# The first stage of a four-layer residual kernel: M opened by identity times W0, and T1 to T4 taken out of PSUM

## The chip, the cores and the metric

The kernel runs on one core of one Trainium2 chip. TensorE (PE), VectorE (DVE), ScalarE (ACT), GpSimd (POOL) and SyncE (SP) each work through a queue of their own and wait for one another by semaphores. The metric is device time in microseconds; the kernel before takes 471.43 us, the median of three runs (471.41 to 471.56).

## The reference

x is 2 x 1024 x 256, fp32, and each of the two batches has eight conditioning values. Four residual layers follow one another:

```
x = x + x @ W_base.T + b_base + 2 * sum_e cond[b,e] * (x @ As[e].T) @ Bs[e].T
x = x + x @ (sum_g cond[b,g] * weight[g] * mask).T + bias
x = x + sum over the top 2 experts e: w_e * mlp_e(x)  + mlp_shared(x)   # gelu(gate)*up, then down; w = softmax of cond, normalised
x = x + (silu(x @ W_up[e].T + b_up[e]) * (x @ W_gate[e].T + b_gate[e])) @ W_down[e].T + b_down[e]   # e = argmax cond
```

The kernel works in fp32 accuracy: every operand of a large product is split in a high and a low part (fp32r), and three matmuls replace one.

## The kernel before

**Layers 1 and 2 are one matrix per batch.** With W0 = I + W_base + lora of the batch (rows are outputs) and W1 the masked mixture of the second layer, x2 = x M + b_eff with M = W0^T (W1^T + I) and b_eff = (W1 + I) b0 + b1. The first stage makes M for batch 0, then for batch 1: `w0(b)` builds lora + I in a PSUM bank, `w0_base` adds W_base for batch 0 by a matmul with the identity and ScalarE copies the bank to `w0i`; for batch 1 VectorE adds W_base in `w0_add`. The mixture of W1 is summed for batch 0 on VectorE (L958, L963) and for batch 1 on ScalarE and GpSimd (L498, L408). `w1t` transposes it, `w1_mask` multiplies by the transposed mask and adds the identity on the diagonal blocks. `m_product` makes M in a bank, `m_high` (ScalarE) and `m_low` (VectorE) split it. `be` makes (W1 + I) b0.

**Tokens.** `xt(b, c)` transposes a chunk of 512 tokens into two accumulator banks, `xt_high` and `xt_low` split them, `x2(b, c, m)` is six matmuls that write bank 2m+c, and `x2_out` adds b_eff and stores the block in `x_f`.

**Layers 3 and 4** run in 28 steps n of two halves. The gate and up products use seven Strassen-Winograd products (`m1` to `m7`, three matmuls each) of weight combinations with token combinations: B11, B21, B22 are blocks of x, T1 to T4 differences of blocks that `combine_t` makes. Each has a high part (`high_t`, ScalarE) and a low part (`low_t`, VectorE or GpSimd). GpSimd's `combine` and `low_*` and ScalarE's `high_*` prepare the weights of each step (`weights(n)`). Step 0 is interleaved by hand with the first two layers of batch 1.

**Order.** There is no scheduler: each engine's program is written out, and what stands behind a waiting instruction waits too. The router (softmax and top two of cond) is `router_1` and `router_2`, ten tiny VectorE instructions, needed first by the gates of step 0. PE's order in the first stage: mask transposes (L779), `w1t(0)` (L771), `w0_base` (L706), `xt(0,0)` (L724), `m_product(0)` (L734), `be(0)` (L743), `x2(0,0,0)` (L760), `w1t(1)`, `xt(0,1)`, three more `x2`, `m1(0)`, then `m_product(1)`.

## Time and profile before

| | |
|---|---|
| median of three runs | 471.43 us |
| profiled execution, its own time | 471.27 us |
| its span | 469.3 us |
| PE busy | 456.0 us, 97% |
| DVE busy | 367.1 us, 78% |
| ACT busy | 328.8 us, 70% |
| POOL busy | 309.2 us, 66% |

The times of the trace count from the start of the span, which is 1.97 us shorter than the execution's own time. In a timeline row the first number is the start, the second how long the group lasted; what stands in brackets is the idle time before it and who ended it. A plain fp32 matmul leaves two records (two passes), an fp32r matmul or a transpose one. Matmul records overlap, so the distance from one start to the next tells more than a record's length.

### The profile page before, as it was taken

What the parts mean: (1) busy time and instruction counts of PE and PEld (TensorE: products, weight loads), DVE (VectorE), ACT (ScalarE), POOL (GpSimd) and SP (SyncE); (2) the same over time, 40 slices, a digit from 0 to 9 for tenths busy, and PEclk for the clock granted to TensorE, in tenths of its full rate; (3) what the DMA queues carried; (4) which work ended last, traced back from release to release, by engine and by line L of the source; (5) the groups of instructions that cost most, each with busy time, mean ns of one, the idle gap of its engine ahead of it and who ended that gap; (6) DMA issues with size and microseconds to landing.
All of it is one profiled execution on the core that took longest, in us unless ns stands there. A gap on an engine that the chain in (4) does not pass through costs nothing.

```text
span 469.3 us, 6355 instructions
## 1 busy us (share of the span) xinstructions
PE 456.0 (97%) x2032; PEld 374.3 (80%) x2032; DVE 367.1 (78%) x464; ACT 328.8 (70%) x622; POOL 309.2 (66%) x305
## 2 busy tenths in 40 slices
PE   7889999999999999999999999999999999998995
PEld 6677888888888888888888888888888888785874
DVE  5997576888877676668868888777768787899876
ACT  6558566777777666776668777776667767887652
POOL 4768567667776677566676677666675676769710
PEclk9999999999999999999999999999999999999999
DMA  8910040165400754004031040220400000000043
GB/s 259 383 54 1 0 135 1 40 160 72 135 1 6 191 74 135 0 1 136 1 91 44 1 134 1 69 67 1 134 0 1 1 1 1 1 1 0 0 78 103
DMA packets 58976, 29.52 MB, mean 63 GB/s; under 512 B 40384, under 2 KB 53312, under 8 KB 58944
## 3 DMA queue, kind: packets, MB, share of 16 engines
q1 hardware_dynamic: 56320, 28.47, 21.9%
q10 hardware_dynamic: 2624, 0.66, 0.6%
q8 instruction: 16, 0.26, 0.2%
q14 instruction: 16, 0.13, 0.1%
HBM read 27.02 MB, written 2.10 MB: 62 GB/s over the span
## 4 chain that ended last, share of the span: by engine, by line
PE 86%; DVE 8%; issue 3%; DMA 1%; POOL 1%; ACT 0%; SPq 0%; DVEq 0%; POOLq 0%
PE bank L864 21%; PE bank L811 18%; PE bank L805 18%; PE bank L807 18%; PE bank L867 10%; PE bank L760 1%; DVE g_f L1099 1%; DMA l_nat<-in_L_cond_weight_dram 1%; DVE bank L963 1%; DVE h_lo L1106 1%; DVE t_lo L1057 1%; POOL t_lo L451 1%; DVE t_lo L1017 1%; PE bank L877 0%; DVE x_f L1034 0%
## 5 line engine op out<-in xcount | busy, mean ns | idle before, releaser
L811 PE MATMUL bank<-t_lo,gu_hi 128*128 128x512 f32 x392 | 152.9, 390 | 0.6 <-POOL t_lo L451 0.6
L805 PE MATMUL bank<-t_hi,gu_hi 128*128 128x512 f32 x392 | 153.0, 390 | 0.0
L807 PE MATMUL bank<-t_hi,gu_lo 128*128 128x512 f32 x392 | 152.5, 389 | 0.0
L1106 DVE TENSOR_TENSOR h_lo<-g_f,h_hi 128x512 fp32r<-128x512 f32 x112 | 113.5, 1014 | 36.5 <-ACT h_hi L602 36.4
L602 ACT ACTIVATE h_hi<-g_f 128x512 fp32r<-128x512 f32 x112 | 70.2, 630 | 44.6 <-DVE g_f L1094 33.8
L441 POOL TENSOR_TENSOR gu_lo<-s_f,gu_hi 128x512 fp32r<-128x512 f32 x56 | 75.0, 1340 | 23.2 <-ACT gu_hi L557 23.2
L864 PE MATMUL bank<-h_hi,dn_lo 128*128 128x512 f32 x224 | 87.8, 392 | 2.4 <-DVE h_lo L1106 2.4
L864 PE MATMUL bank<-h_hi,dn_hi 128*128 128x512 f32 x224 | 87.2, 389 | 0.0
L811 PEld LDWEIGHTS bank<-t_lo,gu_hi 128*128 128x128 f32 x392 | 73.6, 188 | 17.1 <-POOL t_lo L451 1.5
L805 PEld LDWEIGHTS bank<-t_hi,gu_hi 128*128 128x128 f32 x392 | 73.6, 188 | 15.9 <-DVE m_lo L1027 0.5
L807 PEld LDWEIGHTS bank<-t_hi,gu_lo 128*128 128x128 f32 x392 | 73.6, 188 | 15.1
L430 POOL TENSOR_TENSOR gu_lo<-raw_gu,gu_hi 128x256 fp32r<-128x256 f32 x56 | 45.9, 819 | 59.2 <-ACT gu_hi L548 59.1
L867 PE MATMUL bank<-h_lo,dn_hi 128*128 128x512 f32 x224 | 69.0, 389 | 0.0
L446 POOL TENSOR_TENSOR dn_lo<-raw_dn,dn_hi 128x512 fp32r<-128x512 f32 x28 | 36.3, 1298 | 43.2 <-ACT dn_hi L561 43.2
L1094 DVE SCALAR_TENSOR_TENSOR g_f<-g_f,w_pass,u_f 128x512 f32<-128x512 f32 x48 | 55.6, 1157 | 1.7
L864 PEld LDWEIGHTS bank<-h_hi,dn_lo 128*128 128x128 f32 x224 | 42.0, 188 | 13.4 <-DVE h_lo L1106 4.2
L867 PEld LDWEIGHTS bank<-h_lo,dn_hi 128*128 128x128 f32 x224 | 42.1, 188 | 8.8
L864 PEld LDWEIGHTS bank<-h_hi,dn_hi 128*128 128x128 f32 x224 | 42.1, 188 | 8.5
L572 ACT ACTIVATE u_f<-bank 128x512 f32<-128x512 f32 x56 | 33.2, 592 | 22.2 <-PE bank L811 22.0
L576 ACT ACTIVATE u_f<-bank 128x512 f32<-128x512 f32 x56 | 33.2, 593 | 17.6 <-PE bank L811 17.5
L1094 DVE SCALAR_TENSOR_TENSOR g_f<-g_f,w_pass,bank 128x512 f32<-128x512 f32 x48 | 35.5, 740 | 10.4 <-PE bank L811 10.2
L593 ACT ACTIVATE g_f<-bank 128x512 f32<-128x512 f32 x48 | 28.8, 599 | 18.8 <-PE bank L811 15.5
(117 smaller groups left out, 603.5 us busy)
## 6 DMA issues: line engine op xcount, KB each, us to landing
raw_gu<-n_L_cond_skill_gate_dram SPq DMA_DIRECT2D x8, 512.0 KB, 4.2
raw_gu<-in_L_cond_skill_up_dram SPq DMA_DIRECT2D x8, 512.0 KB, 5.6
raw_dn<-n_L_cond_skill_down_dram SPq DMA_DIRECT2D x8, 512.0 KB, 6.4
l_nat<-in_L_cond_weight_dram SPq DMA_DIRECT2D x8, 256.0 KB, 4.6
x_nat<-in_x_dram SPq DMA_DIRECT2D x4, 512.0 KB, 6.1
raw_dn<-_L_cond_shared_down_dram SPq DMA_DIRECT2D x4, 512.0 KB, 6.7
raw_gu<-_L_cond_shared_gate_dram SPq DMA_DIRECT2D x3, 512.0 KB, 4.2
raw_gu<-in_L_cond_shared_up_dram SPq DMA_DIRECT2D x3, 512.0 KB, 5.1
```

Source lines behind the costliest of these rows:

```text
L430: nc.gpsimd.tensor_tensor(gu_lo[:, n % 2, a, A11:A22, :], raw_gu[:, n // 2 % QPP, a, :, j * P:(j + 1) * P], gu_hi[:, n % 2, a, A11:A22, :] ...
L441: nc.gpsimd.tensor_tensor(gu_lo[:, n % 2, a, S1:, :], s_f[:, a, :, :], gu_hi[:, n % 2, a, S1:, :].bitcast(F32), ALU.subtract).then_inc(sc_ ...
L446: nc.gpsimd.tensor_tensor(dn_lo[:, n % 2, :, :], raw_down(n), dn_hi[:, n % 2, :, :].bitcast(F32), ALU.subtract).then_inc(dn_lo_ok, 1)
L572: nc.scalar.activation(u_f[:, j % 2, 0, :], b_ps[j % 2][:, :], ACT.Copy).then_inc(u2_cp, 1)
L602: nc.scalar.activation(h_hi[:, t, :], g_f[:, t, :], ACT.Copy).then_inc(hhi_ok, 1)
L805: nc.tensor.matmul(bank[:, :], gu_hi[:, n % 2, a, w, :], t_hi[b][:, t, :], start=start, stop=False, skip_group_check=True)
L807: nc.tensor.matmul(bank[:, :], gu_lo[:, n % 2, a, w, :], t_hi[b][:, t, :], start=False, stop=False, skip_group_check=True)
L811: nc.tensor.matmul(bank[:, :], gu_hi[:, n % 2, a, w, :], t_lo[b][:, t, :], start=False, stop=True, skip_group_check=True).then_inc(made, 1)
L864: nc.tensor.matmul(acc[2 * m + c][:, :], w[:, n % 2, u, m * P:(m + 1) * P], h_hi[:, t, :], start=first and w is dn_lo, stop=False, skip_gr ...
L867: mm = nc.tensor.matmul(acc[2 * m + c][:, :], dn_hi[:, n % 2, u, m * P:(m + 1) * P], h_lo[:, t, :], start=False, stop=(n == LAST[group] an ...
L1094: nc.vector.scalar_tensor_tensor(out=g_f[:, t, :], in0=g_f[:, t, :], scalar=w_pass[:, group, p:p + 1], in1=lin, op0=ALU.mult, op1=ALU.mult ...
L1106: nc.vector.tensor_tensor(h_lo[:, t, :], g_f[:, t, :], h_hi[:, t, :].bitcast(F32), ALU.subtract).then_inc(hlo_ok, 1)
```

## The change

**M of batch 0.** `w0_base` goes. The new `m_open` writes W0^T into M's bank with four matmuls w0i x identity, and `m_product(0)` adds W0^T W1^T on top, so `w1_mask(0)` adds no identity any more. VectorE adds the base weights for both batches (`w0_add(b)`), and ScalarE's copy of W0 goes. Since `be(0)` now gives W1 b0 alone, GpSimd makes b0 + b1 once (`b01_col`).

**Router.** `router_1` goes from ahead of `w1_mask(0)` to step 0, and `router_2` from ahead of the first `x2_out` to behind the four `xt_low` of batch 1.

**T1 to T4 of batch 0.** `combine_t0` reads one operand from the accumulator bank and adds b_eff in the same instruction.

**Order of PE, ACT and POOL.** `xt(0,1)` stands ahead of the first `x2`, `be(0)` behind `w1t(1)`; `m6(0)` ahead of `xt(1,0)` and `m7(0)` ahead of `xt(1,1)`, which now also wait for the T's, because these still read the banks.

```
@@ gpsimd
+            pool.wait_ge(s_b0, 16)
+            pool.wait_ge(s_b1, 16)
+            nc.gpsimd.tensor_tensor(b01_col[:, :], b0_col[:, :], b1_col[:, :], ALU.add).then_inc(b01_ok, 1)
...
             weights(0)
-            low_t(0, B21)
+            for i in (B21, T1, B22, T4):
+                low_t(0, i)
             low_s(0, 1)
-            for i in (B22, T1, T4):
-                low_t(0, i)
@@ scalar
-            for g in range(4, 7):
+            for g in range(4, 6):
                 scale_l1(g)
             act.wait_ge(maskt_tp, 1)
...
-            act.wait_ge(w0_mm, 1)
-            nc.scalar.activation(w0i[:, :, 0, :], w0_bank(0)[:, :].rearrange("p (k d) -> p k d", k=KD), ACT.Copy
-                                 ).then_inc(w0_ok, 1)
-            scale_l1(7)
+            for g in range(6, G):
+                scale_l1(g)
...
             xt_high(0, 0)
             m_high(0)
+            xt_high(0, 1)
             high_a1(0, 0)
             high_a22(0)
             high_s(0, 0)
-            xt_high(0, 1)
             high_a1(0, 1)
-            high_t(0, B11)
-            high_t(0, B21)
+            for i in (B11, B21):
+                high_t(0, i)
             high_s(0, 1)
+            for i in (T1, T2):
+                high_t(0, i)
             seed(0)
-            for i in (B22, T2, T3, T1):
+            for i in (T3, B22):
                 high_t(0, i)
...
                     copy_u2(0)
+                    high_t(0, T4)
                     nonlinear(0, 0)
                     m_high(1)
                     copy_u3(0)
-                    high_t(0, T4)
@@ tensor
-            def w0_base():
-                pe.wait_ge(s_wb, 16)
-                for k in range(KD):
-                    mm = nc.tensor.matmul(w0_bank(0)[:, k * D:(k + 1) * D], ident[:, :], wb[:, k, :],
...
+            def m_open():
+
+                pe.wait_ge(w0_ok, KD)
+                for k in range(KD):
+                    for cb in range(KD):
+                        nc.tensor.matmul(m_bank(0)[:, cb * D + k * P:cb * D + (k + 1) * P],
+                                         w0i[:, k, 0, cb * P:(cb + 1) * P], ident[:, :],
+                                         start=(k == 0 and cb == 0), stop=False, skip_group_check=True)
...
             w1t(0)
-            w0_base()
+            m_open()
             xt(0, 0)
-            pe.wait_ge(w0_ok, 1)
             m_product(0)
+            pe.wait_ge(w0_ok, B * KD)
+            xt(0, 1)
+            x2(0, 0, 0)
+            w1t(1)
             pe.wait_ge(s_b0, 16)
             be(0)
-            x2(0, 0, 0)
-            w1t(1)
-            pe.wait_ge(w0_ok1, KD)
-            xt(0, 1)
...
             m2(0)
+            m6(0)
             pe.wait_ge(x2_f, 2)
+            pe.wait_ge(t_ok[T4], 1)
             xt(1, 0)
-            m6(0)
+            m7(0)
             pe.wait_ge(x2_f, 4)
+            for i in (T1, T2, T3):
+                pe.wait_ge(t_ok[i], 1)
             xt(1, 1)
-            m7(0)
@@ vector
-            router_1()
+            w0_add(0)
             w1_mask(0)
+            w0_add(1)
...
+            def combine_t0(i):
...
+                if i == T1:
+                    m, c, out, other = 0, 1, t_f(0), x_block(0, 0, 0)
...
+                dve.wait_ge(x2_mm, c * KD + m + 1)
+                nc.vector.scalar_tensor_tensor(out=out, in0=acc[2 * m + c][:, :], scalar=b_eff[:, 0, m:m + 1],
+                                               in1=other, op0=ALU.add, op1=ALU.subtract).then_inc(t_ok[i], 1)
...
             xt_low(0, 0)
-            w0_add()
             m_low(0)
+            xt_low(0, 1)
+            w1_mask(1)
             b_add(0)
-            router_2()
             x2_out(0, 0, 0)
-            w1_mask(1)
-            xt_low(0, 1)
...
                     b_add(1)
+                    router_1()
                     m_low(1)
                     add_c22(0)
                     xt_low(1, 0)
                     xt_low(1, 1)
+                    router_2()
+                    dve.wait_ge(r_w, 3 + B)
```

PE from `w1t(0)` to the first `x2`, before:

```order
L771 MATMUL bank<-ident,w_nat 128x128 x4
L706 MATMUL bank<-wb,ident 128x256 x2
L724 MATMUL bank<-ident,x_nat 128x128 x8
L734 MATMUL bank<-w1it,w0i 128x256 x4
L743 MATMUL bank<-b_col,w1it 128x1 x4
L760 MATMUL bank<-t_hi,m_hi 128x512 x2
```

The same place of the changed kernel (L774 is `w1t`, L727 `m_open`, L718 `xt`, L737 `m_product`, L763 `x2`):

```order
L774 MATMUL bank<-ident,w_nat 128x128 x4
L727 MATMUL bank<-ident,w0i 128x128 x4
L718 MATMUL bank<-ident,x_nat 128x128 x8
L737 MATMUL bank<-w1it,w0i 128x256 x4
L718 MATMUL bank<-ident,x_nat 128x128 x8
L763 MATMUL bank<-t_hi,m_hi 128x512 x2
```

Two matmuls with 256 columns make way for four with 128, the second chunk's transposes come ahead of the first `x2`, and `be(0)` has moved behind it.

DVE from the last sum of W1 to the first block of x2, before:

```order
L963 SCALAR_TENSOR_TENSOR w_nat<-l_nat,cond_r,bank 128x512
L988 RECIPROCAL r_inv<-r_sum 128x2
L991 TENSOR_SCALAR top_p<-top_e,r_inv 128x2 x2
L994 TENSOR_TENSOR r_sum<-top_p 128x2
L980 TENSOR_TENSOR w1it<-bank,mask_t 128x256
L983 TENSOR_TENSOR w1it<-w1it,ident 128x128
L980 TENSOR_TENSOR w1it<-bank,mask_t 128x256
L983 TENSOR_TENSOR w1it<-w1it,ident 128x128
L1017 TENSOR_TENSOR t_lo<-bank,t_hi 128x512 x2
L972 TENSOR_TENSOR w0i<-bank,wb 128x256 x2
L1027 TENSOR_TENSOR m_lo<-bank,m_hi 128x512
```

The same place of the changed kernel (L977 is `w0_add`, L985 the mask, L1025 `xt_low`, L1038 `m_low`):

```order
L968 SCALAR_TENSOR_TENSOR w_nat<-l_nat,cond_r,bank 128x512
L977 TENSOR_TENSOR w0i<-bank,wb 128x256 x2
L985 TENSOR_TENSOR w1it<-bank,mask_t 128x256 x2
L977 TENSOR_TENSOR w0i<-bank,wb 128x256 x2
L1025 TENSOR_TENSOR t_lo<-bank,t_hi 128x512 x2
L1038 TENSOR_TENSOR m_lo<-bank,m_hi 128x512
L1025 TENSOR_TENSOR t_lo<-bank,t_hi 128x512 x2
```

Four router rows and two identity rows have gone from ahead of the mask's end, and two rows of `w0_add(0)` have come.

DVE at the start of step 0, before:

```order
L1023 TENSOR_TENSOR b_eff<-bank,b_col 128x2
L1027 TENSOR_TENSOR m_lo<-bank,m_hi 128x512
L1065 TENSOR_TENSOR g_f<-bank,u_f 128x512
L1017 TENSOR_TENSOR t_lo<-bank,t_hi 128x512 x4
L1072 TENSOR_TENSOR g_f<-bank,u_f 128x512
```

The same place of the changed kernel (L995 to L1001 is `router_1`, L1005 to L1014 `router_2`, L1094 and L1101 are `add_c22` and `add_c12`):

```order
L1033 TENSOR_TENSOR b_eff<-bank,b_col 128x2
L995 RECIPROCAL r_inv<-r_sum 128x2
L998 TENSOR_SCALAR top_p<-top_e,r_inv 128x2 x2
L1001 TENSOR_TENSOR r_sum<-top_p 128x2
L1038 TENSOR_TENSOR m_lo<-bank,m_hi 128x512
L1094 TENSOR_TENSOR g_f<-bank,u_f 128x512
L1025 TENSOR_TENSOR t_lo<-bank,t_hi 128x512 x4
L1005 RECIPROCAL r_inv<-r_sum 128x2
L1007 MEMSET w_pass 128x2
L1009 TENSOR_SCALAR w_raw<-top_p,r_inv 128x2 x2
L1012 TENSOR_SCALAR w_part<-w_raw 128x4
L1014 SCALAR_TENSOR_TENSOR w_pass<-w_raw,w_part 128x2x2
```

`router_1` now stands ahead of `m_low(1)`, and `router_2` ahead of the first `add_c12`.

## Rows read from the trace of the kernel before

**Rows 1.** The page: busy time, share of the span and instructions of each engine.

```profile
PE 456.0 (97%) x2032; PEld 374.3 (80%) x2032; DVE 367.1 (78%) x464; ACT 328.8 (70%) x622; POOL 309.2 (66%) x305
```

**Rows 2.** Waits of PE from 43 us on: us in total, times, longest.

```profile
PE bank L864 <- DVE h_lo L1106: 2.4, 4, 1.1
```

**Rows 3.** Windows: stretch, its length, then busy us (x instructions) of each engine.

```profile
11.30:28.10 16.80, 13.36 (x72) 10.55 (x73) 16.34 (x33) 9.35 (x18) 12.19 (x14) 1.00 0.89 314
28.10:49.30 21.20, 20.75 (x102) 16.86 (x102) 17.36 (x24) 15.01 (x29) 17.52 (x17) 1.00 0.01 2
```

**Rows 4.** Timeline of PE, 12 to 50 us: start, us, engine, line, what.

```profile
12.87 1.03 PE L706 MATMUL bank<-wb,ident 128*128 128x256 f32 x4
13.73 1.04 PE L724 MATMUL bank<-ident,x_nat 128*128 128x128 f32 x8
...
16.34 1.10 PE L734 MATMUL bank<-w1it,w0i 128*128 128x256 f32 x4 [1.57 <-DVE w1it L983]
17.65 1.13 PE L734 MATMUL bank<-w1it,w0i 128*128 128x256 f32 x4 [0.21 <-DVE w1it L983]
18.62 0.95 PE L743 MATMUL bank<-b_col,w1it 128*128 128x1 f32 x8
...
25.34 0.69 PE L760 MATMUL bank<-t_hi,m_hi 128*128 128x512 f32 x2 [1.24 <-issue]
...
28.14 0.39 PE L805 MATMUL bank<-t_hi,gu_hi 128*128 128x512 f32 x1
...
28.82 1.89 PE L734 MATMUL bank<-w1it,w0i 128*128 128x256 f32 x8
...
36.27 0.50 PE L805 MATMUL bank<-t_hi,gu_hi 128*128 128x512 f32 x1
...
38.11 0.50 PE L811 MATMUL bank<-t_lo,gu_hi 128*128 128x512 f32 x1 [0.41 <-POOL t_lo L451]
...
43.92 0.39 PE L805 MATMUL bank<-t_hi,gu_hi 128*128 128x512 f32 x1
...
49.36 0.39 PE L805 MATMUL bank<-t_hi,gu_hi 128*128 128x512 f32 x1
```

**Rows 5.** Timeline of DVE, 12 to 37 us.

```profile
12.24 0.16 DVE L988 RECIPROCAL r_inv<-r_sum 128x2 f32<-128x2 f32 x1
...
13.41 1.24 DVE L994 TENSOR_TENSOR r_sum<-top_p 128x2 f32<-128x2 f32 x1
...
15.02 1.17 DVE L983 TENSOR_TENSOR w1it<-w1it,ident 128x128 f32<-128x128 f32 x1
...
18.72 0.74 DVE L972 TENSOR_TENSOR w0i<-bank,wb 128x256 f32<-128x256 f32 x2
...
20.12 0.15 DVE L998 RECIPROCAL r_inv<-r_sum 128x2 f32<-128x2 f32 x1
...
22.10 0.75 DVE L1034 TENSOR_SCALAR x_f<-bank,b_eff 128x512 f32<-128x512 f32 x1
...
30.68 1.76 DVE L1049 TENSOR_TENSOR x_nat<-x_f 128x512 f32<-128x512 f32 x1
...
35.52 0.69 DVE L1027 TENSOR_TENSOR m_lo<-bank,m_hi 128x512 fp32r<-128x512 f32 x1 [1.21 <-ACT m_hi L536]
```

**Rows 6.** Timeline of POOL: the end of batch 1's sum, and one `low_t`.

```profile
14.78 2.67 POOL L408 TENSOR_TENSOR u_f<-u_f,g_f 128x512 f32<-128x512 f32 x2
...
30.48 1.41 POOL L451 TENSOR_TENSOR t_lo<-x_f,t_hi 128x512 fp32r<-128x512 f32 x1 [0.27 <-ACT t_hi L541]
```

**Rows 7.** DMA issues to 35 us: KB each, median us to landing.

```profile
wb<-in_L_cond_W_base_dram SPq DMA_DIRECT2D x1, 256.0 KB, 5.4
```

**Rows 8.** Timeline of SP: the issue of that transfer.

```profile
6.49 0.47 SPq L308 DMA_DIRECT2D wb<-in_L_cond_W_base_dram  x1
```

**Rows 9.** Timeline of ACT: its share of W1, parts 4 to 6.

```profile
11.16 1.93 ACT L498 ACTIVATE g_f<-l_nat,cond_r 128x512 f32<-128x512 f32 x3
```

**Rows 10.** The tile l_nat: ns min/median/max, first and last start.

```profile
L963 DVE SCALAR_TENSOR_TENSOR bank<-l_nat,cond_r,bank x6: 754/756/757, 5.8 to 10.7; 128x512 f32<-128x512 f32 x6
```

More of the change, by code:

```diff
@@ L92, in cond_residual_stack @@
         b1_col = sb("b1_col", [P, KD])
+        b01_col = sb("b01_col", [P, KD])
         b_eff = sb("b_eff", [P, B, KD])
@@ L716, in _ @@
             pe.wait_ge(asw_ok, B)
+            w0(0)
             w0(1)
-            w0(0)
             def xt(b, c):
@@ L735, in m_product @@
                                               w0i[:, k, b, cb * P:(cb + 1) * P], w1it[:, k, b, :],
-                                              start=(k == 0 and cb == 0), stop=(k == KD - 1),
+                                              start=(b > 0 and k == 0 and cb == 0), stop=(k == KD - 1),
                                               skip_group_check=True)
@@ L965, in _, with w0_add @@
                                                    op0=ALU.mult, op1=ALU.add).then_inc(w1_sum[0], 1)
-            def w0_add():
-                dve.wait_ge(w0_mm1, 1)
+            def w0_add(b):
+                dve.wait_ge(w0_mm, b + 1)
                 dve.wait_ge(s_wb, 16)
                 for k in range(KD):
-                    nc.vector.tensor_tensor(w0i[:, k, 1, :], w0_bank(1)[:, k * D:(k + 1) * D], wb[:, k, :],
-                                            ALU.add).then_inc(w0_ok1, 1)
+                    nc.vector.tensor_tensor(w0i[:, k, b, :], w0_bank(b)[:, k * D:(k + 1) * D], wb[:, k, :],
+                                            ALU.add).then_inc(w0_ok, 1)
             def w1_mask(b):
@@ L1021, in b_add @@
                 dve.wait_ge(be_mm, b + 1)
+                if b == 0:
+                    dve.wait_ge(b01_ok, 1)
                 dve.wait_ge(s_b1, 16)
-                nc.vector.tensor_tensor(b_eff[:, b, :], be_bank(b)[:, 0:KD], b1_col[:, :], ALU.add).then_inc(be_ok, 1)
+                nc.vector.tensor_tensor(b_eff[:, b, :], be_bank(b)[:, 0:KD], b1_col[:, :] if b else b01_col[:, :],
+                                        ALU.add).then_inc(be_ok, 1)
             def m_low(b):
@@ L1035, in x2_out @@
                                         ).then_inc(x2_f, 1)
+            def combine_t0(i):
+                if i == T1:
+                    m, c, out, other = 0, 1, t_f(0), x_block(0, 0, 0)
+                    dve.wait_ge(*x_ready(0, 0, 0))
+                elif i == T2:
+                    m, c, out, other = 1, 1, t_f(1), t_f(0)
+                    dve.wait_ge(t_ok[T1], 1)
+                elif i == T3:
+                    m, c, out, other = 1, 1, t_f(2), x_block(0, 0, 1)
+                    dve.wait_ge(*x_ready(0, 0, 1))
+                else:
+                    m, c, out, other = 1, 0, t_f(3), t_f(1)
+                    dve.wait_ge(t_ok[T2], 1)
+                dve.wait_ge(x2_mm, c * KD + m + 1)
+                nc.vector.scalar_tensor_tensor(out=out, in0=acc[2 * m + c][:, :], scalar=b_eff[:, 0, m:m + 1],
+                                               in1=other, op0=ALU.add, op1=ALU.subtract).then_inc(t_ok[i], 1)
             def combine_t(group, i):
```

20 lines of the change are left out of this document (9 added, 11 removed).

## The prediction, written before the changed kernel had run

> **What bounds the kernel now.** I read the page first: PE is busy 97% of the span, no other engine over 78% [rows 1]. Then PE's waits from 43 us on: four waits of 2.4 us in all, in 426 us [rows 2]. From there PE never runs dry, and nothing in the change touches that part, so whatever PE gains by 49.36 us, where `m6` of step 1 starts, comes off the end one for one, and nothing else does. Last the windows: between 11.3 and 49.3 us PE is busy 13.36 + 20.75 = 34.11 of 38.0 us [rows 3], 3.9 us idle. Since a record's tail overlaps its successor, starts give a little more: `m_product(0)` should start at 14.6 us behind eight transposes and starts at 16.34, its second half at 17.65; `x2` stands still ahead of 25.34 [rows 4]. About 4.9 us by starts. That is the ceiling, unless PE's work changes.
>
> Who makes PE wait is read in DVE's timeline. `router_1` runs from 12.24 to 14.65: four instructions on two columns, 2.41 us [rows 5]. The last alone takes 1.24, the identity add at 15.02 takes 1.17 (to 16.19), and GpSimd's neighbouring additions last 1.34 each and end near 16.1 and 17.45 [rows 5, 6]: a DVE instruction that reads only SBUF seems to wait until the running GpSimd instruction ends. The reads of a bank don't: six of L963 took 754 to 757 ns, with GpSimd busy beside some [rows 10]. "GPSIMD Engine Reference" of the Trainium skill (Specifications) says the interfaces to SBUF are shared, with contention where DVE has two SBUF inputs or a two-port mode. The trace agrees as far as it goes. By that rule alone nothing says how often the moved router is held: never gives rival A, each time rival D.
>
> **Part 1, M of batch 0.** Removed from the path: `router_1` (2.41) and two identity adds (1.17 and about 1.04). Added ahead of the mask: `w0_add(0)`, the same form as 18.72, 0.74 for two [rows 5]. W_base was issued at 6.49 and lands 5.4 later, 11.9 [rows 7, 8], in time. So `w0_add(0)` runs 12.3 to 13.0. Mask^T needs ScalarE: parts 4 and 5 end at 11.16 + 2/3 x 1.93 = 12.45 [rows 9], the copy at about 13.0. Mask products to 13.8, `w0_add(1)` to 14.5. PE: `m_open` is eight passes of 128 columns, half of L706's four passes of 256 per pass; these take 13.73 - 12.87 = 0.86 by starts, so 0.9 at equal columns. Bounds: 0.86 (what it replaces) to 1.9 (the eight passes of 256 at 28.82 [rows 4]); I take 0.9, since the columns are equal. 13.1 to 14.0; transposes 0.9 to 14.9; `m_product(0)` as one piece of 1.8 by the eight passes at 28.82 ends at 16.75. Before it ended at 17.65 + 1.13 = 18.78 [rows 4]. **Gain here 2.0 us.**
>
> **Part 2, to the start of `m1(0)`.** Now the order counts. PE fills the time of `m_high(0)` (16.85 to 17.45) with `xt(0,1)`, to 17.6. `x2(0,0,0)` 17.6 to 19.3 with a short wait for `m_low`; `w1t(1)` 0.45 to 19.75 (POOL's sum is ready at 17.45 [rows 6]); `be(0)` 0.85 (0.95 with its tail [rows 4]), to 20.6; three `x2` at 1.4 each (two fill 25.34 to 28.14 [rows 4]) to 24.7. DVE has both `xt_low` of chunk 1 done by 19.5, so the 1.24 us ahead of 25.34 has no successor. `m1(0)` starts at 24.7 instead of 28.14: **3.4 us ahead**. DVE limits almost as much: `w1_mask(1)` starts at 19.9 and its two identity adds meet GpSimd's `weights(0)`, ends 21.5 to 22.2, first block of x2 at 22.0, hardly sooner than 22.10 before [rows 5]. `low_t` of B11 is held to about 24.7, when `m1(0)` wants it at 25.15: a margin of 0.4.
>
> **Part 3, T1 to T4.** Before, T3 took 1.76 at 30.68 [rows 5], with GpSimd's 1.41 beside it [rows 6]. Out of a bank each costs as L963, 0.755 [rows 10], about 0.85 a piece with a wait on the one before. Bounds: 0.75 (the block at 22.10) to the 1.76 of T3 [rows 5]; the form is L963's, so I take that. DVE: second block of chunk 1, T1 25.3, T2 26.1, last block 26.8, T3 27.5, `low_t` T2 28.2, T4 28.8 to 29.5, `low_t` T3 held by GpSimd's low part of B22 (1.3 to 1.4 [rows 6]) to 31.1. PE meanwhile: `m1(0)` 0.7, `m_product(1)` 1.7 and `be(1)` 0.85 [rows 4], to 27.9; `seed(0)` ends at 28.0, `m2(0)` and `m6(0)` to 29.4, `xt(1,0)` waits for T4 0.2, `m7(0)` and `xt(1,1)` to 32.2, `m5(0)` to 32.9. The new waits on the T's cost 0.2; behind that wait stands all of PE, but T4 misses it narrowly.
>
> **Part 4, the router in step 0.** `b_add(1)` now at 31.2, then `router_1`. Bounds: 0.6 if nothing holds it, up to three GpSimd instructions of 1.3 each, 3.9. It took 2.41 where GpSimd was busy all the time, and it is so here (low parts of B22, T4 and S back to back), so 2.4: to 33.7. `m_high(1)` is there at 31.7, so `m_low(1)`, 0.7, comes at 34.4 because of the router, and `m1(1)` starts then, not at 32.9: **PE loses 1.5 us**. Before it started at 36.27 [rows 4]: the lead is down to 1.9. But the stop at 38.11 for T4's low part (0.41 behind the tail of the record before, 0.6 by starts [rows 4]) doesn't come back, since GpSimd is done with it at 32.3 and PE wants it at 35.5: **+0.6**. `router_2` follows the `xt_low` at 37.4 and takes 2.0, as 20.12 to 22.10 [rows 5]; `add_c12(0)` ends at 40.2, `m5(1)` needs it at 41.2 (before it started at 43.92 [rows 4]). Hidden, by a margin of 1.0; the down product's blocks of x2 by about the same.
>
> The small edits cost nothing: `b01_col` is one GpSimd instruction on two columns, at most the 1.34 of a 512-column one [rows 6] and I say 0.2, ahead of `weights(0)` at 17.45, whose result PE wants at 24.7. If that cover were gone, it would cost itself. ScalarE's mask copy delays part 6 of W1 to 13.6, and GpSimd takes it at 14.7 [rows 6]. The copy of W0 stood on a ScalarE that is busy 9.35 of 16.8 us there [rows 3]. SP's queue is unchanged, and from 28.1 on the DMA share is 0.01 [rows 3]: what step 0 wants has landed, so an earlier PE meets no transfer there.
>
> **Sum.** +2.0 (M), +1.4 (no stop ahead of the third `x2`, `be` and transposes in the shadow of `m_high`), -0.2 (T4), -1.5 (router ahead of `m_low(1)`), +0.6 (T4's low part in time), +0.4 (stops of 0.1 to 0.2 around `xt(1,0)`, `m7(0)` and `m1(1)` at 31 to 36 us, which the new order covers; the ceiling above contains them): 2.7 us. `m6` of step 1 starts at 46.7 instead of 49.36 [rows 4]. The profiled execution took 471.27, so 468.57; the median of the runs is 0.16 higher: **468.7 us**.
>
> **Rivals.**
>
> A. The router isn't held: GpSimd happens to be between instructions, or two of the four fit behind one. Then `m_low(1)` waits only for `m_high(1)` and the 1.5 stays: 471.43 - 4.2 = 467.2, and 0.3 for a router of 0.6, 467.5 us. For it: `m_high(1)` stopped DVE for 1.21 before [rows 5], so the router could fill such a gap. Against: `router_1` took 2.41 before. Chance 0.2, time 467.0 to 468.0.
>
> B. DVE is the bound of the new order: its chain from the first block of x2 (22.0 against 22.10 before) to T4 has margins of 0 to 0.4 against PE. If `weights(0)` holds each identity add and each `low_t` a full 0.7 to 1.3 longer, `seed(0)`, `xt(1,0)` and everything behind come 1.0 to 1.4 later. 471.43 - 2.7 + 1.3 = 470.0 us. For it: the 1.76 of T3 shows what a held instruction of 512 columns costs, and two identity adds and three `low_t` still read SBUF alone. Against: the margins are only used up in part. Chance 0.17.
>
> C. The gain is given back: PE gets ahead, but step 0's ScalarE and GpSimd work does not, and PE waits in step 1 for what it did not wait for before. For it: ScalarE's `copy_u2(1)` is at 40.3, when PE wants it at 40.4. Against: from 28 to 49 us ScalarE was busy 15.01 and GpSimd 17.52 of 21.2 us [rows 3], so both have room to follow, and their share over the span is 70% and 66% [rows 1]. Within 0.2% of 471.43: chance 0.08.
>
> D. Slower: the two router parts sit on DVE between `low_t` T3 and `add_c12(0)`, and each of their SBUF-only instructions is held for a whole GpSimd instruction of 1.3 us: three in `router_1` (35.3, so `m1(1)` at 36.0), four in `router_2` (39.1 to 44.4). `add_c12(0)` ends at 45.1 and PE's `m5(1)`, which waits for it, starts 1.2 later than the 43.92 before: 472.6 us. It decides once the ten instructions together take more than 4.4 + (43.9 - 40.2) = 8.1 us; against it speaks that they took 4.4 before. Chance 0.04.
>
> The forecast itself, 468.0 to 469.4, has the remaining 0.51.
>
> **How the numbers follow.** A change of 0.2%, 0.94 us, is about what can be told from none. Faster by more: forecast, A and B, 0.88; within: 0.08; slower: 0.04. The range holds A's centre and B's, 467.2 to 470.4, and leaves out A's outer part, C and D, about 0.18.
>
> **What would show it.** `m_product(0)` one piece, ending near 16.8; `m1(0)` near 24.7; no `[idle]` ahead of the third `x2`; T1 to T4 at 0.75 each; a wait of PE of about 1.5 for `m_low` ahead of `m1(1)`, with `router_1` of about 2.4 on DVE in front of it; `m6` of step 1 near 46.7, and from there on the same distances as before. If `m1(0)` comes after 25.5, part 2 or B is the error; if the wait ahead of `m1(1)` is missing, part 4 is; if the lead at 47 us isn't there at the end, the premise is.

## The result, and the profile after

The changed kernel takes 468.03 us in the median of four runs (467.43, 467.51, 468.56, 468.70), the kernel before 471.42: a ratio of 0.9926, 95% interval 0.9911 to 0.9941. The forecast was 468.7. The profiled execution took 468.56 with a span of 466.5 us.

Half of the runs lie near 467.5 and half near 468.6; below these are the lower and the upper level. Six more runs of the same kernel (experiment 1) fell the same way. This is the point at which forecast and rival A part, so both levels were traced. The levels don't go with PE's mean granted clock: it was 0.998, 0.999, 0.996, 1.000 and 0.999 in the five runs of the lower level and 0.998, 0.995 and three times 1.000 in those of the upper.

The page gives PE 98% of the span:

```profile
PE 455.7 (98%) x2036; PEld 374.6 (80%) x2036; DVE 365.8 (78%) x464; ACT 328.5 (70%) x621; POOL 309.0 (66%) x306
```

Against [rows 1] DVE is busy 1.3 us less and the others as before to 0.3 us; the span is 2.8 us shorter. The windows, with the second one ending where `m6` of step 1 starts:

```profile
11.30:28.10 16.80, 16.41 (x96) 13.90 (x97) 14.14 (x27) 10.72 (x21) 14.53 (x15) 1.00 0.89 314
28.10:46.40 18.30, 17.02 (x82) 13.87 (x82) 16.97 (x29) 13.03 (x26) 15.55 (x16) 1.00 0.00 1
```

In the first window PE is busy 16.41 of 16.8 us instead of 13.36 [rows 3]. In the second it lacks 1.28 us. PE's timeline (start, us, engine, line, what) shows where:

```profile
13.01 1.16 PE L727 MATMUL bank<-ident,w0i 128*128 128x128 f32 x8
14.00 1.04 PE L718 MATMUL bank<-ident,x_nat 128*128 128x128 f32 x8
14.88 1.89 PE L737 MATMUL bank<-w1it,w0i 128*128 128x256 f32 x8
...
24.67 0.39 PE L807 MATMUL bank<-t_hi,gu_hi 128*128 128x512 f32 x1
...
34.03 0.50 PE L807 MATMUL bank<-t_hi,gu_hi 128*128 128x512 f32 x1 [1.28 <-DVE m_lo L1038]
```

L727 is `m_open`, then come the transposes and `m_product(0)` in one piece, to 16.77 (before it ended at 18.78). 24.67 is `m1(0)` (before 28.14), 34.03 is `m1(1)` (before 36.27 [rows 4]). `m6` of step 1 follows at 46.44, before at 49.36. Behind it nothing is new: 466.5 - 46.44 is 420.1 us, 469.3 - 49.36 was 419.9.

The 1.28 is the whole idle time of PE in the second window. DVE's timeline ahead of it:

```profile
28.39 0.74 DVE L1063 SCALAR_TENSOR_TENSOR x_nat<-bank,b_eff,x_nat 128x512 f32<-128x512 f32 x1
29.05 0.68 DVE L1086 TENSOR_TENSOR t_lo<-x_nat,t_hi 128x512 fp32r<-128x512 f32 x1
29.65 0.15 DVE L1033 TENSOR_TENSOR b_eff<-bank,b_col 128x2 f32<-128x2 f32 x1
29.72 0.16 DVE L995 RECIPROCAL r_inv<-r_sum 128x2 f32<-128x2 f32 x1
29.91 2.23 DVE L998 TENSOR_SCALAR top_p<-top_e,r_inv 128x2 f32<-128x2 f32 x2
32.18 1.19 DVE L1001 TENSOR_TENSOR r_sum<-top_p 128x2 f32<-128x2 f32 x1
33.30 0.68 DVE L1038 TENSOR_TENSOR m_lo<-bank,m_hi 128x512 fp32r<-128x512 f32 x1
```

and GpSimd's beside it:

```profile
29.14 1.74 POOL L455 TENSOR_TENSOR t_lo<-x_f,t_hi 128x512 fp32r<-128x512 f32 x1 [1.35 <-ACT t_hi L542]
30.84 1.27 POOL L455 TENSOR_TENSOR t_lo<-x_nat,t_hi 128x512 fp32r<-128x512 f32 x1
32.08 1.27 POOL L445 TENSOR_TENSOR gu_lo<-s_f,gu_hi 128x512 fp32r<-128x512 f32 x1
```

Read the two side by side. T4 (L1063) and `low_t` of T3 (L1086) are not held. GpSimd started its `low_t` at 29.14, 0.09 us after DVE's, and took 1.74 instead of 1.27: here GpSimd was held. Then each of the router's three instructions behind the reciprocal, all on two columns, ends with one GpSimd instruction: the first `top_p` near 30.9, the second near 32.1, the sum at 33.37. `m_low(1)` comes behind them, and PE waits for it.

### The profile page after: what moved, and what is told of

The parts are those of the page before. It is cut to its first block, busy times and chain, and to the rows that moved or that the text cites. A ratio compares the mean times of both kernels' runs of the same rounds, so it can differ in the third digit from the quotient of the medians.

```text
span 466.5 us, 6369 instructions
## 1 busy us (share of the span) xinstructions
PE 455.7 (98%) x2036; PEld 374.6 (80%) x2036; DVE 365.8 (78%) x464; ACT 328.5 (70%) x621; POOL 309.0 (66%) x306
## 4 chain that ended last, share of the span: by engine, by line
PE 90%; DVE 6%; issue 2%; DMA 1%; SPq 0%; ACT 0%; DVEq 0%
PE bank L866 21%; PE bank L807 18%; PE bank L809 18%; PE bank L813 18%; PE bank L869 10%; PE bank L763 2%; DVE g_f L1128 1%; DMA l_nat<-in_L_cond_weight_dram 1%; DVE bank L968 1%; DVE t_lo L1086 1%; DVE h_lo L1135 1%; DVE top_p L998 0%; PE bank L879 0%; PE bank L718 0%; PE bank L737 0%
## 5 line engine op out<-in xcount | busy, mean ns | idle before, releaser
L445 POOL TENSOR_TENSOR gu_lo<-s_f,gu_hi 128x512 fp32r<-128x512 f32 x56 | 73.8, 1318 | 23.4 <-ACT gu_hi L558 23.4
```

Source lines behind the costliest of these rows:

```text
L445: nc.gpsimd.tensor_tensor(gu_lo[:, n % 2, a, S1:, :], s_f[:, a, :, :], gu_hi[:, n % 2, a, S1:, :].bitcast(F32), ALU.subtract).then_inc(sc_ ...
```

## The experiments

Numbers of runs count the profiled one. The kernel before, run beside the experiments, had medians of 471.10 and 471.11 us.

**1. The changed kernel again.** No edit.

> The changed kernel once more, unaltered, as the yardstick for the others on this chip. Its four runs fell in two pairs, 467.4 to 467.5 and 468.6 to 468.7 us. If the 1.1 us between the pairs is a property of the chip or of the session, the five runs here agree within 0.3 us; if it is a matter of where each execution starts (the warm-up, the first DMAs), they spread over both values. TensorE's wait of 1.3 us ahead of the m1 at 34.03 should be there again.

Measured: 467.44, 467.51, 467.57, 468.49, 468.69, 469.03; ratio 0.9937 [0.9924, 0.9950]. With the four above: five runs at 467.4 to 467.6, five at 468.5 to 469.0. This profiled execution (467.57) is of the lower level. DVE's timeline:

```profile
29.56 0.16 DVE L995 RECIPROCAL r_inv<-r_sum 128x2 f32<-128x2 f32 x1
29.75 1.12 DVE L998 TENSOR_SCALAR top_p<-top_e,r_inv 128x2 f32<-128x2 f32 x2
30.90 1.15 DVE L1001 TENSOR_TENSOR r_sum<-top_p 128x2 f32<-128x2 f32 x1
31.97 0.68 DVE L1038 TENSOR_TENSOR m_lo<-bank,m_hi 128x512 fp32r<-128x512 f32 x1
```

and GpSimd's:

```profile
28.98 1.73 POOL L455 TENSOR_TENSOR t_lo<-x_f,t_hi 128x512 fp32r<-128x512 f32 x1 [1.36 <-ACT t_hi L542]
30.75 1.29 POOL L455 TENSOR_TENSOR t_lo<-x_nat,t_hi 128x512 fp32r<-128x512 f32 x1
```

Both `top_p` instructions end with one GpSimd instruction, so the router took 2.5 us and not 3.65. PE hardly waits (0.14 us by starts ahead of `m1(1)`): `m1(1)` starts at 32.71, `m6` of step 1 at 45.06, 1.38 earlier than in the other trace. The spans differ by 1.0, because 0.29 of the lead is lost again at the first down product:

```profile
46.71 0.50 PE L866 MATMUL bank<-h_hi,dn_lo 128*128 128x512 f32 x1
```

It starts 1.65 behind `m6`, in the upper trace 1.36 behind it (47.80), because DVE's blocks of x that it reads are done at 46.66 only (L1045, 45.26 + 1.40). In these two traces the levels are one hold or two on the same pair. What seems to decide, by their times, is whether GpSimd has its next instruction at hand when the first ends. That is `low_t` of T4, which wants ScalarE's high part. In the upper trace this was done at 30.69 and GpSimd got free at 30.88: it went straight on (30.84, records overlap) and came in ahead of DVE's second product. In the lower trace DVE and GpSimd run 0.16 us earlier and ScalarE, paced by PE's banks, only 0.02: high part at 30.67, GpSimd free at 30.71, and it started 0.04 behind its predecessor's end. The second product slipped in.

Where the 0.16 comes from can be followed back in the same two traces. ScalarE copies the transposed `bs_nat` out of its bank at 7.46 in the upper and at 7.36 in the lower trace, and from there on its and GpSimd's sums for batch 1 run 0.10 to 0.12 earlier in the lower one, while DVE agrees to 0.02 up to 20.3. There `w1_mask(1)`'s first identity add takes 0.29 in the upper trace and is held, 0.82, in the lower one. DVE is then 0.54 late, and its `low_t` of B11 meets another GpSimd instruction: 1.47 in the upper trace, 0.77 in the lower. The sum of the two, -0.54 + 0.70, is the 0.16.

**2. Router 1 in a gap of GpSimd.** Before this run one theory was that these instructions take their 3.6 wherever they stand.

```
@@ order of VectorE, step 0
             combine_t0(T3)
+            router_1()
             low_t(0, T2)
...
-                    router_1()  # (behind b_add(1))
```

> The first router part (four instructions) goes from behind b_add(1) to right behind T3, where GpSimd is idle (27.8 to 29.1 us in the changed kernel). Theory (a VectorE instruction that reads only SBUF waits for GpSimd's running instruction): the four take 0.6 to 0.9 us instead of 3.6, T4 is 0.6 late and costs TensorE 0.3, m_low(1) comes right behind m_high(1) at 31.7, m1(1) starts at 32.8 to 33.1 instead of 34.03: 0.8 to 1.1 us faster than the changed kernel. Rival (the four cost some 3.6 us wherever they stand, by their own waits): T4 is 3.6 late, TensorE waits 3 us ahead of xt(1,0), and it is 1.5 us or more slower than the changed kernel.

Measured: 467.47, 467.69, 468.97, 469.08, 469.12, 469.46; ratio 0.9949 [0.9935, 0.9963]. The median is 1.0 above the changed kernel's, where I had expected 0.8 to 1.1 below. GpSimd stood idle from 27.7 to 29.1 us, and DVE's timeline in the execution of 467.69 is:

```profile
27.93 0.36 DVE L998 TENSOR_SCALAR top_p<-top_e,r_inv 128x2 f32<-128x2 f32 x2
28.33 0.16 DVE L1001 TENSOR_TENSOR r_sum<-top_p 128x2 f32<-128x2 f32 x1
```

With GpSimd idle the three cost 0.52 us instead of 2.3 to 3.4. That it is a hold, and no cost of their own, is settled. Not all is free in this order, though: DVE's `low_t` of T3 now starts behind GpSimd's instruction (29.67 against 29.09) and takes 1.25 instead of 0.68. `m1(1)` started at 33.02. But most runs stayed at the upper level, so something else is late in them.

**3. The same kernel once more,** to catch that level.

> The version with the first router part in GpSimd's gap once more, for its trace. Its runs fell at 467.5 to 467.7 and at 469.0 to 469.5 us, and the trace at hand is of the lower level, with nothing held. If this one is of the upper level, then either SBUF-only instructions of VectorE ahead of T4 are held by GpSimd (T4 late, TensorE waits ahead of xt(1,0)), or the clock of TensorE is below 1.0 in the first 13 us.

Measured: 469.10, span 467.0. The first router part was again not held. DVE in `router_2`, 10 us later:

```profile
37.40 0.79 DVE L1009 TENSOR_SCALAR w_raw<-top_p,r_inv 128x2 f32<-128x2 f32 x1
38.22 0.66 DVE L1012 TENSOR_SCALAR w_part<-w_raw 128x4 f32<-128x4 f32 x1
38.92 1.22 DVE L1014 SCALAR_TENSOR_TENSOR w_pass<-w_raw,w_part 128x4 f32<-128x4 f32 x1
40.17 0.69 DVE L1101 TENSOR_TENSOR g_f<-bank,u_f 128x512 f32<-128x512 f32 x1
```

and what PE does about it:

```profile
40.92 0.50 PE L807 MATMUL bank<-t_hi,gu_hi 128*128 128x512 f32 x1 [0.64 <-DVE g_f L1101]
```

L1014 ends at 40.14, as does GpSimd's low part of the down weights (38.82 to 40.12, 512 columns), which had started 0.1 us before it. In the changed kernel's trace L1014 took 0.16 (at 39.19), and `router_2` lay beside GpSimd instructions of 256 columns and about 0.75 us. `add_c12(0)` (L1101) ends at 40.86 and `m5(1)` waits for it; by starts that costs 0.8 of the 1.28 by which `m6` of step 1 is later here (46.57) than in the other trace of this order (45.29). Neither of the two causes that I had listed was it. The margin of 1.0 that the prediction gave `router_2` is gone in this order. One trace shows it; that all the upper runs of experiment 2 are of this kind is inferred.

**4. Router 1 off DVE, but for its reciprocal.** ScalarE makes both products and their sums, at 19.16 to 19.82, ahead of a stop of 0.64 us in which it waits for GpSimd.

```
+ act.wait_ge(r_inv_ok, 1)
+ for b in range(B):
+     nc.scalar.activation(top_p[:, b, :], top_e[:, b, 0:2], ACT.Copy, scale=r_inv[:, b:b + 1],
+                          accum_out=r_sum[:, b:b + 1]).then_inc(r_s2, 1)
- nc.vector.tensor_scalar(top_p ...) x2; nc.vector.tensor_tensor(r_sum ...)
# the reciprocal stays on VectorE, behind w0_add(1)
```

> ScalarE makes top_p and its sum (two activations with accumulation, in its idle time near 19 us), VectorE keeps only the reciprocal; the router's second part stays. Nothing of the first part is left between b_add(1) and m_low(1). Theory (only the held router part stood ahead of m_low(1)): m1(1) starts when m_high(1) and m_low(1) are done, about 32.6, so 1.3 to 1.4 us faster than the changed kernel. Rival (the lead is given back, because step 0's ScalarE and VectorE cannot follow an earlier TensorE): the wait moves to m7(1) or m5(1) near 39 us and less than 0.5 us comes out.

Measured: 467.21, 467.24, 467.24, 467.52, 468.14; ratio 0.9920 [0.9908, 0.9933]. The median is 0.8 under the changed kernel's, 0.3 under its lower level, with one run of the five at 468.14; the 1.3 to 1.4 that I had expected are what it is under the upper level (468.6). DVE now waits for ScalarE ahead of `m_low(1)`:

```profile
31.98 0.69 DVE L1037 TENSOR_TENSOR m_lo<-bank,m_hi 128x512 fp32r<-128x512 f32 x1 [2.21 <-ACT m_hi L537]
```

So with the router gone from there `m_low(1)` starts right behind `m_high(1)` (31.35 + 0.60), which is the next limit. At the lower level it started 0.32 behind the end of `m_high(1)` (31.97 against 31.65), since the held sum ended at 32.05. By the clock of the trace both start alike, because this execution is 0.29 later from its first stage on (`m1(0)` at 24.95). So the one hold of the lower level cost PE little, 0.14 by starts. PE still waits 0.29 us for `x_f` ahead of the first down product at 47.02, as it does at the lower level.

**5. Router 1 split over the first stage:** reciprocal and products behind `w0_add(1)`, the sum ahead of `w1_mask(1)`, all on DVE.

```
  w0_add(1)
+ router_0()    # reciprocal, two products
  ...
  xt_low(0, 1)
+ router_1()    # the sum
  w1_mask(1)
  ...
- router_1()    # step 0
```

> The reciprocal and the two products of the router's first part go behind w0_add(1) (14.5 us), its sum ahead of w1_mask(1) (19.3 us); GpSimd is busy at both places. Theory of the hold: the two products take one or two of GpSimd's instructions of 1.35 us. With one, xt_low(0,0) is still done by 17.4 and all of the 1.3 us ahead of m1(1) comes out; with two, m_low(0) is 1.2 us late and the kernel is about as fast as the changed one. Rival (no hold, the instructions are just slow): the same time in both places, and no alignment of their ends with the ends of GpSimd's instructions.

Measured: 467.56, 467.62, 467.82, 467.82, 468.35; ratio 0.9928 [0.9916, 0.9941]. `m1(1)` starts at 32.70. The products took 0.36 at 14.76: neither was held, which neither case of the theory had, although GpSimd does its four additions from 12.12 to 17.67. But these leave pauses of about 0.15 between them: one ends at 14.82 (13.54 + 1.28), the next starts at 14.97, and the two products stand just there. The sum was held, 0.69 instead of 0.16. So the time depends on the place, against the rival, and how many holds a pair of products costs depends on the pause that it meets. Four of the five runs lie at 467.56 to 467.82, the fifth at 468.35.

**6. The router back to the front, the rest of the change kept.**

```
+ router_1()   # behind w_nat(0)'s sum, ahead of w0_add(0)
+ router_2()   # ahead of x2_out(0,0,0)
- router_1(), router_2() in step 0
```

> The changed kernel with both router parts back at their places of before (the first ahead of w0_add(0) and the mask, the second ahead of the first x2_out), all else as changed. Theory (each SBUF-only instruction waits for GpSimd, and what counts is what stands behind it): w0_add(0) starts 2.3 us later, m_product(0) ends near 18.9 instead of 16.6, the first x2_out comes 4 us later, and with it m1(0) by 2.5 to 3.5; the wait for m_low(1) is gone. Sum: 2.5 to 3.8 us slower than the changed kernel's lower level of 467.5, so 470.0 to 471.3. Rival (moving the router only moves its cost from one critical place to another): within 1 us of the changed kernel.

Measured: median of 12 runs 471.48 (469.27 to 472.93); ratio 1.0004 [0.9987, 1.0020]. The whole gain is gone, and a little more than the 470.0 to 471.3 that I had expected. PE's timeline:

```profile
15.11 2.07 PE L727 MATMUL bank<-ident,w0i 128*128 128x128 f32 x8 [2.11 <-DVE w0i L977]
16.98 1.81 PE L718 MATMUL bank<-ident,x_nat 128*128 128x128 f32 x8
```

`m_open` waits 2.11 us for `w0_add(0)`, which is the router's 2.1 (12.21 to 14.31). Then the same instructions take nearly twice as long. The windows (last but two: PE's granted clock):

```profile
13.00:15.00 2.00, 0.01 (x1) 0.00 (x0) 1.97 (x5) 0.93 (x2) 1.75 (x2) 1.00 1.09 376
15.00:17.00 2.00, 1.89 (x9) 1.89 (x10) 1.38 (x5) 0.00 (x0) 1.86 (x2) 0.54 1.09 379
17.00:18.60 1.60, 1.60 (x9) 1.60 (x8) 0.00 (x0) 0.52 (x1) 1.60 (x4) 0.51 1.08 383
```

The clock fell to about 0.5, the 1.2 GHz level, after PE had stood still for 2.1 us. `m1(0)` started at 28.50, 0.36 later than before the change. That the pause took the clock down was a guess after this run, so it was tested.

The spread of the 12 runs goes with the clock too. Their mean granted clock, over the whole span, was 0.998 and 1.000 in the two runs under 469.8 us, 0.996 in the five from 469.94 to 471.61, 0.994 at 471.83 and 0.993 in the four from 472.22 to 472.93.

**7. The same, with PE kept busy.** Eight matmuls of the identity with itself stand in the place of the wait; their result isn't used.

```
+ for i in range(8):
+     nc.tensor.matmul(banks[0][:, 0:P], ident[:, :], ident[:, :], start=True, stop=True)
  m_open()
```

> The version with the router back in its old places (471.5 us), and eight matmuls identity x identity into a free bank behind w1t(0), which fill 1.8 us of TensorE's 2.1 us of idle ahead of m_open. There the granted clock was 0.54 and 0.51 from 15 to 18.6 us, and m_open and xt(0,0) took 1.87 and 1.65 us from start to start instead of 1.0 and 0.9. Theory (the idle time took the clock down): with the filling the clock stays at 1.0, both take their normal time, and the kernel is 1.2 to 1.8 us faster. Rival (the first stage of this order is bound by VectorE and GpSimd all the same): under 0.4 us.

Measured: 469.74 to 470.38 in six runs, median 469.94; ratio 0.9971 [0.9959, 0.9984]. 1.5 us faster than experiment 6 by the medians, and the spread of 3.7 us became 0.6. PE:

```profile
15.42 1.16 PE L727 MATMUL bank<-ident,w0i 128*128 128x128 f32 x8 [0.17 <-DVE w0i L980]
16.42 1.04 PE L718 MATMUL bank<-ident,x_nat 128*128 128x128 f32 x8
```

`m_open` starts 0.3 later than in experiment 6 and takes 1.00 instead of 1.87 by starts; the granted clock is 1.00 from 13 to 18.6 us. But this execution had its fall earlier:

```profile
8.00:12.00 4.00, 3.95 (x14) 3.43 (x15) 3.48 (x6) 3.97 (x10) 2.71 (x4) 0.57 1.09 380
```

It came behind pauses of 1.01 and 0.66 us, well ahead of the filling, at a place where little waits for PE. The trace of experiment 10 has the same (0.59 from 8 to 12 us, behind pauses of 1.37 and 0.47), and that of experiment 6 has not, with pauses of 0.76 and 0.66. So a fall doesn't need a pause of 2.1 us, and this one trace can't show that the filling prevented the later one; for that speak the six times, which lie within 0.6 us. What the low clock costs where it falls in experiment 6 is shown by the rows: `m_open` and `xt(0,0)` take 3.52 us there by starts and 1.87 here, 1.65 less. That is about the 1.5 between the medians, of the 3.4 us by which experiment 6 is slower than the changed kernel.

**8. The kernel before with only the router moved.**

```
- router_1()   # first stage
- router_2()
+ router_1()   # step 0, behind b_add(1)
+ router_2()   # step 0, ahead of add_c12(0)
```

> The kernel before with one thing changed: both router parts go to their new places in step 0 (the first behind b_add(1), the second behind the four xt_low of batch 1). Putting the router back cost 3.4 us, so if the router alone is the change, this is 467.5 to 469 us. Theory (every part of the new order is needed to use the time): w1_mask(0) runs 2.2 us earlier, m_product(0) ends near 16.9, but the stop ahead of the third x2 and the held T's stay, and the first router part stands ahead of m_low(1): 469.3 to 470.5 us, 0.9 to 2.1 faster than before.

Measured: 469.43 to 469.98 in five runs, median 469.51; ratio 0.9966 [0.9952, 0.9979], 1.6 us faster than before. PE:

```profile
14.70 1.11 PE L734 MATMUL bank<-w1it,w0i 128*128 128x256 f32 x4
16.02 1.13 PE L734 MATMUL bank<-w1it,w0i 128*128 128x256 f32 x4 [0.21 <-DVE w1it L983]
...
23.02 0.70 PE L760 MATMUL bank<-t_hi,m_hi 128*128 128x512 f32 x2 [0.57 <-issue]
```

`m_product(0)` ends at 17.15 with the identity adds still on DVE; the stop ahead of the third `x2` is half of what it was [rows 4], and `m1(0)` comes at 25.83, 2.3 earlier. At the end 1.6 of it is left; PE waits 0.18 for `m_low(1)` and 0.28 for T4's low part in step 0.

**9. The changed kernel without `m_open`:** DVE adds the identity for batch 0 again.

```
- m_open()
+ pe.wait_ge(w0_ok, KD)
# w1_mask(0) adds the identity, m_product(0) opens the bank, b_add(0) takes b1
```

> The changed kernel without m_open: VectorE adds the identity to the masked W1 of batch 0 again (two held additions of 128 columns), b_eff of batch 0 is made as before. TensorE saves the 1.0 us of m_open, VectorE's second half of the mask is ready at 16.1 to 16.2 instead of 13.8. Theory: m_product(0) falls in two pieces again and ends 0.5 to 1.0 us later, so 0.5 to 1.0 us slower. Rival (m_open costs TensorE what the additions cost VectorE): within 0.3 us.

Measured: 467.69 to 468.07 in six runs, median 467.78, one level; ratio 0.9925 [0.9911, 0.9940]. DVE:

```profile
13.46 1.06 DVE L988 TENSOR_TENSOR w1it<-w1it,ident 128x128 f32<-128x128 f32 x1
14.45 0.41 DVE L985 TENSOR_TENSOR w1it<-bank,mask_t 128x256 f32<-128x256 f32 x1
14.89 1.04 DVE L988 TENSOR_TENSOR w1it<-w1it,ident 128x128 f32<-128x128 f32 x1
```

Both adds are held (1.06 and 1.04 for 128 columns) and PE waits 0.28 for the second. `xt(0,1)` starts 0.35 later, `m1(0)` at 25.01, and the end is 0.3 above the changed kernel's lower level, under its median. `m_open` takes PE nearly as long as the adds delay it: by the times the rival held, not the 0.5 to 1.0 that I had expected.

The single level fits experiment 1. PE is 0.35 later here, ScalarE with it, and DVE and GpSimd are not. The router in step 0 on DVE:

```profile
29.69 1.12 DVE L996 TENSOR_SCALAR top_p<-top_e,r_inv 128x2 f32<-128x2 f32 x2
30.85 0.16 DVE L999 TENSOR_TENSOR r_sum<-top_p 128x2 f32<-128x2 f32 x1
```

and on GpSimd:

```profile
31.10 1.29 POOL L455 TENSOR_TENSOR t_lo<-x_nat,t_hi 128x512 fp32r<-128x512 f32 x1 [0.45 <-ACT t_hi L542]
```

GpSimd waits 0.45 for the high part of T4, and the whole of router 1 is through before that comes, its sum unheld (0.16). That this margin is why there is one level is my reading; only one execution of this kernel was traced.

**10. T1 to T4 from SBUF again.**

```
- combine_t0(T1); combine_t0(T2); ... combine_t0(T3); ... combine_t0(T4)
+ combine_t(0, T1); ... combine_t(0, T2); combine_t(0, T3); ... combine_t(0, T4)
```

> The changed kernel with T1 to T4 of batch 0 made from the blocks in SBUF as before, TensorE's order and waits as changed. Theory: T1, T2 and T3 wait for GpSimd's low parts of B21 and T1, 1.0 to 1.8 us each instead of 0.74, T4 ends 1.2 to 2 us later, TensorE waits ahead of xt(1,0) by as much; some of it is covered by the wait ahead of m1(1) where there is one. 0.8 to 1.6 us slower than the changed kernel. Rival (T's have slack, the change is decoration): within 0.3 us.

Measured: 469.35 to 470.59 in nine runs, median 469.51; ratio 0.9964 [0.9953, 0.9975]; 1.5 us slower than the changed kernel's median, as expected. DVE:

```profile
25.63 1.00 DVE L1070 TENSOR_TENSOR x_nat<-x_f 128x512 f32<-128x512 f32 x1
...
27.32 0.69 DVE L1075 TENSOR_TENSOR x_nat<-x_f,x_nat 128x512 f32<-128x512 f32 x1
27.93 1.75 DVE L1078 TENSOR_TENSOR x_nat<-x_f 128x512 f32<-128x512 f32 x1
```

T1 and T3 are held 0.3 and 1.1 us, T2 is not. `m1(1)` comes at 35.79 with a wait of 1.46. The router behind the T's is held twice in the pair here too (2.25 for both `top_p`), as at the changed kernel's upper level. Against that level (468.6) this kernel is 0.9 slower, against the lower one 2.0. The profiled execution is 0.5 late at `m1(0)`, through the low clock from 8 to 12 us (experiment 7), which is no part of this.

**11. The order of chunk 1 back.**

```
PE:  be(0), x2(0,0,0), w1t(1), xt(0,1)    instead of  xt(0,1), x2(0,0,0), w1t(1), be(0)
DVE: b_add(0), x2_out(0,0,0), w1_mask(1), xt_low(0,1)
                                          instead of  xt_low(0,1), w1_mask(1), b_add(0), x2_out(0,0,0)
```

> The changed kernel with the order of chunk 1 as before: xt(0,1) and its splits behind the first x2, be(0) ahead of it, w1_mask(1) ahead of xt_low(0,1). Theory: TensorE idles through m_high(0) and m_low(0) and stands still ahead of the third x2 as it did before (1.2 us); m1(0) starts 1.2 to 1.8 us later, and the time is 1.0 to 1.8 us longer. Rival (VectorE's chain sets the pace of this stretch, and the order of TensorE only moves its idle time): within 0.4 us.

Measured: 468.18, 468.26, 468.31, 468.31, 469.39, 469.41; ratio 0.9945 [0.9928, 0.9962]. Two levels again, the lower one 0.8 above the changed kernel's lower one (467.5), less than the 1.0 to 1.8 expected. PE stops 0.50 us ahead of the third `x2`:

```profile
22.56 0.71 PE L763 MATMUL bank<-t_hi,m_hi 128*128 128x512 f32 x2 [0.50 <-issue]
...
25.40 0.39 PE L807 MATMUL bank<-t_hi,gu_hi 128*128 128x512 f32 x1
```

**12. The version the runs point to:** experiment 4 and, in step 0, the block of x that the down product wants ahead of `low_h(0,1)`.

```
- low_h(n, 1)      # where it stood
  x2_out(1, 1, 0), x2_out(1, 1, 1)
+ low_h(n, 1)      # behind them
```

> The version with the first router part on ScalarE (467.2 us), and in step 0 the last two blocks of x2 of batch 1 ahead of the second low part of h on VectorE, since the down product waited 0.3 us for them. Theory (this is the last wait of TensorE in the first 50 us): 0.3 us faster than that version, 466.9 to 467.2, and one level instead of two. Rival (the low part of h is wanted just as soon): no gain, TensorE waits for h_lo instead.

Measured: 466.73, 466.83, 466.89, 467.26; ratio 0.9904 [0.9889, 0.9919]: 1.2 us faster than the changed kernel's median, 4.2 than the kernel before, and 0.4 than experiment 4. Four runs are few to call one level. The wait for `x_f` is gone:

```profile
46.90 0.39 PE L870 MATMUL bank<-h_hi,dn_lo 128*128 128x512 f32 x1
```

## Why the prediction was right, step by step

**The premise held for the upper level, and not quite for the lower.** From `m6` of step 1 to the end it is 419.9 us before, 420.1 in the upper trace and 420.4 in the lower. At the lower level 0.3 to 0.5 of the lead is given back, 0.29 of it at the first down product (experiment 1), where the prediction had called the blocks of x2 hidden by about 1.0.

**Part 1: the time was right (16.77 for 16.75), its cause was shared out wrongly.** I gave the 2.0 us to the router and the identity adds together. Experiment 8 moves the router alone, and `m_product(0)` ends at 17.15, 1.6 earlier; experiment 9 puts the adds back and ends 0.3 above the lower level. The adds are held as I read from [rows 5], but `m_open` takes its 1.0 us from the same path. Once the router is away, the identity part is worth 0.3 us or less. [rows 5, 6] were misread in one point: GpSimd's additions don't last 1.34 each, but 1.26 to 1.28, with pauses of about 0.15 between them. It matters in part 4.

**Part 2: right in the total (`m1(0)` at 24.67 for 24.7).** The order of chunk 1 alone is worth 0.8 us (experiment 11), not the 1.4 that the sum gave for this part: with the earlier router the stop of 1.24 ahead of the third `x2` [rows 4] shrinks to 0.5 to 0.6 without the reordering.

**Part 3: the price of a T was right (0.74 to 0.75 for 0.755 [rows 10]), the hold on `low_t` of T3 was not.** I let GpSimd hold it to 31.1. DVE was 0.09 us ahead and held GpSimd instead, so `b_add(1)` came at 29.65 and the router at 29.7, 1.5 us earlier than forecast. The part as a whole is worth 1.5 us by the medians, 0.9 against the upper level (experiment 10); the sum has no term for it.

**Part 4: the step that was mis-sized, in the other direction.** I took 2.4 us for `router_1` because it had taken 2.41. It took 3.65 (29.72 to 33.37) in the traced execution of 468.56 and 2.5 in that of 467.57. The reason I gave, that GpSimd was busy all the time there and is so here, is the step that failed. In the kernel before, the four additions that it met leave pauses, 5.51 us for four of 1.27:

```profile
11.94 5.51 POOL L408 TENSOR_TENSOR u_f<-u_f,g_f 128x512 f32<-128x512 f32 x4 [0.63 <-ACT g_f L498]
12.43 0.95 DVE L991 TENSOR_SCALAR top_p<-top_e,r_inv 128x2 f32<-128x2 f32 x2
```

The first addition ends at 13.22, the next starts at 13.37, and both products were through at 13.38. In step 0 the low parts follow one another with 0.04 between them or none, and that is where one hold becomes two. That the time came out near the forecast all the same is luck: the router's start, 1.5 us early, and the 1.25 us more that it took nearly cancel, to `m1(1)` at 34.03 (forecast 34.4); without the extra hold it is at 32.71, as rival A has it without its reason. The forecast's "PE loses 1.5" is 1.28 in one trace and 0.14 in the other. The 0.6 for T4's low part came in: no stop at all is left at its place. `router_2` was covered at 37.35 to 39.35, but the margin is as thin as stated (experiment 3).

**The sum.** 2.7 us were forecast; the shift of `m6` is 2.92 at the upper level and 4.30 at the lower. (The sum and the prediction's own times part by 0.2: a lead of 1.9 at `m1(1)` and 0.6 for T4's low part make 2.5. The traces have 2.24 and 0.68 at the upper level.) Rival A's time, 467.5, is the lower level to 0.1 us, the forecast's 468.7 the upper one, and the median of 468.03 is the middle between them, which no run had. With five runs of ten at each level, the chances of 0.2 and 0.51 should have been about even. The profile of before did show one hold for two products, and the pause that let them through. Rival A named the mechanism, two products behind one instruction; only the third is still held. Rivals B, C and D didn't come as a whole; a little of C did, the 0.29 above. B's mechanism, held T's and `low_t`, is what experiment 10 shows, and there 469.5 is near its 470.0.

**What I had not seen.** The kernel before did its first M right behind short pauses, and its clock stayed at 1.00 [rows 3]. With `m_open` behind the router, PE stands still for 2.1 us in one piece (experiment 6), and about 1.5 us more are lost to the clock. So the router's move is more than a saving of its 2.4 us: it is what makes the rest of the change pay. The parts don't add: router alone 1.6, everything but the router 0.0 (interval -0.9 to +0.6 us, from the ratio 0.9987 to 1.0020), all together 3.4.

**What stays open.** Which executions get the second hold was read in one trace of each level only; the 0.1 us in the first stage from which the two part was followed back to ScalarE's copy of the transposed `bs_nat`, what sets that was not, and no run set it on purpose. Which pauses bring PE's clock down stays open too: 2.11 us in experiment 6, but also 1.01 and 1.37 with a second pause behind them in two others. Only one execution of experiment 6 and one of experiment 7 were traced, so that the filling holds the clock up rests on the times of six runs against twelve.
